# Routing half of the batches before, and half during, the expert products of two gated feed-forwards

### What is the reference?

```python
scores = sigmoid(x @ router_weight.T)                 # token x 16 experts
s_choice = scores + router_bias
sg = s_choice.reshape(T, 4, 4)                        # 4 groups of 4 experts
group_scores = top_k(sg, 2)[0].sum(-1)
gmask = the 2 best groups
masked = where(gmask, sg, NEG_INF)                    # layer 2: 0.0 instead
topk_idx = top_k(masked, 4)[1]
w = scores at topk_idx
combine = w / (w.sum(-1) + 1e-20) * 2.5               # layer 2: * 1.0
for e in range(16):
    out += combine[:, e] * ((silu(x @ w_gate[e].T) * (x @ w_up[e].T)) @ w_down[e].T)
x = x + out
```

### What was edited?

Batches 0 to 15 are routed in the first 12 ticks, in the same steps over half the batches. Batches 16 to 31 are routed in the same twelve steps, in every second tick from the nineteenth on. The scratch tiles of the routing hold 16 batches and serve both halves in turn. The first half waits for the scores of its 16 batches alone.

```diff
+        HB = B // 2
+        above, ties, place = m.sb("above", HB, E), m.sb("ties", HB, E), m.sb("place", HB, E)
+        first, best = m.sb("first", HB, E), m.sb("best", HB, 8)
+        group, grank, later = (m.sb(n, HB, G) for n in ("group", "grank", "later"))
...
-                def choose():
-                    dve.wait_ge(s_score, 2)
+                def of_half(tile, r):
+                    return tile[:, HB * r:HB * (r + 1), :]
+
+                def by_group(r):
+                    return of_half(choice, r).rearrange("p b (g k) -> p (b g) k", g=G)
+
+                def choose(r):
+                    dve.wait_ge(s_score, r + 1)
                     R.arrived(dve, f"g{kind}_bias")
-                    link(V.tensor_tensor(choice[:, :, :], score[:, :, :], bcast_mid(W["bias"][:, :], B), ALU.add))
+                    link(V.tensor_tensor(of_half(choice, r), of_half(score, r), bcast_mid(W["bias"][:, :], HB), ALU.add))
...
                 def best_of(b0, b1):
                     for b in range(b0, b1):
-                        V.max(best[:, b, :], choice[:, b, :]).then_inc(s_route, 1)
+                        V.max(best[:, b % HB, :], choice[:, b, :]).then_inc(s_route, 1)
...
-                def route(u, d, g):
-                    k = 2 * u + g
+                def route_step(r, k):
                     if k == 0:
-                        choose()
+                        choose(r)
                     elif k == 1:
-                        group_scores()
+                        group_scores(r)
                     elif k in (2, 3, 4):
                         group_rank(k - 2)
                     elif k == 5:
-                        keep_groups()
-                    elif k in (6, 7, 8, 9):
-                        best_of(8 * (k - 6), 8 * (k - 5))
+                        keep_groups(r)
+                    elif k in (6, 7):
+                        best_of(HB * r + 8 * (k - 6), HB * r + 8 * (k - 5))
+                    elif k == 8:
+                        against_fourth(r)
+                    elif k == 9:
+                        place_ties()
                     elif k == 10:
-                        against_fourth()
+                        keep_best()
                     elif k == 11:
-                        place_ties()
-                    elif k == 12:
-                        keep_best()
-                    elif k == 13:
-                        weights()
+                        weights(r)
+
+                def route(u, d, g):
+
+                    k = 2 * u + g
+                    if k < 12:
+                        route_step(0, k)
+                    elif k >= AHEAD + 2 and k % 2 == 0:
+                        route_step(1, (k - AHEAD - 2) // 2)
```

More of the change, by code:

```diff
@@ L1833, in phase_gated_ffn @@
         score, choice = m.sb("score", B, E), m.sb("choice", B, E)
-        above, ties, place = m.sb("above", B, E), m.sb("ties", B, E), m.sb("place", B, E)
-        first, best = m.sb("first", B, E), m.sb("best", B, 8)
-        group, grank, later = (m.sb(n, B, G) for n in ("group", "grank", "later"))
+        HB = B // 2
+        above, ties, place = m.sb("above", HB, E), m.sb("ties", HB, E), m.sb("place", HB, E)
+        first, best = m.sb("first", HB, E), m.sb("best", HB, 8)
+        group, grank, later = (m.sb(n, HB, G) for n in ("group", "grank", "later"))
         flat_ties, flat_above = (t[:, :, :].rearrange("p b e -> p (b e)") for t in (ties, above))
[L1839 to L1842, removed]
+        hi, lo = (flat_ties[:, n * 2 * HB * G:(n + 1) * 2 * HB * G].rearrange("p (b k) -> p b k", k=2) for n in range(2))
+        high_lo, low_hi = flat_above[:, 0:HB * G], flat_above[:, HB * G:2 * HB * G]
+        gtmp, gcnt = (flat_above[:, n * HB * G:(n + 1) * HB * G].rearrange("p (b g) -> p b g", g=G) for n in (2, 3))
+        n_above, total = m.sb("n_above", HB), m.sb("total", HB)
         combine = choice
@@ L1963, in _, with group_scores @@
                 rows = "p b e -> p (b e)"
-                c4 = choice[:, :, :].rearrange("p b (g k) -> p (b g) k", g=G)
-                pairs = choice[:, :, :].rearrange("p b (g k) -> p (b g) k", g=G)
                 gr = group[:, :, :].rearrange("p b g -> p (b g)")
-                def choose():
-                    dve.wait_ge(s_score, 2)
+                def of_half(tile, r):
[4 more added lines that the diff above has]
+                    dve.wait_ge(s_score, r + 1)
                     R.arrived(dve, f"g{kind}_bias")
-                    link(V.tensor_tensor(choice[:, :, :], score[:, :, :], bcast_mid(W["bias"][:, :], B), ALU.add))
-                def group_scores():
+                    link(V.tensor_tensor(of_half(choice, r), of_half(score, r), bcast_mid(W["bias"][:, :], HB), ALU.add))
+                def group_scores(r):
+                    pairs = by_group(r)
                     V.tensor_tensor(hi[:, :, :], pairs[:, :, 0:2], pairs[:, :, 2:4], ALU.max).then_inc(s_route, 1)
@@ L1994, in group_rank, with keep_groups @@
                     link(V.tensor_reduce(gcnt[:, :, e], gtmp[:, :, e + 1:], AX.X, ALU.add))
-                def keep_groups():
+                def keep_groups(r):
+                    c4 = by_group(r)
                     dve.wait_ge(s_made, G + 2)
@@ L2009, in best_of, with against_fourth @@
                     for b in range(b0, b1):
-                        V.max(best[:, b, :], choice[:, b, :]).then_inc(s_route, 1)
+                        V.max(best[:, b % HB, :], choice[:, b, :]).then_inc(s_route, 1)
                         link.k += 1
-                def against_fourth():
+                def against_fourth(r):
                     dve.wait_ge(s_route, link.k)
                     fourth = bcast_last(best[:, :, TOP - 1], E)
-                    V.tensor_tensor(above[:, :, :], choice[:, :, :], fourth, ALU.is_gt).then_inc(s_route, 1)
+                    V.tensor_tensor(above[:, :, :], of_half(choice, r), fourth, ALU.is_gt).then_inc(s_route, 1)
                     link.k += 1
-                    link(V.tensor_tensor(ties[:, :, :], choice[:, :, :], fourth, ALU.is_equal))
+                    link(V.tensor_tensor(ties[:, :, :], of_half(choice, r), fourth, ALU.is_equal))
                 def place_ties():
@@ L2031, in keep_best, with weights @@
                     link(V.tensor_tensor(place[:, :, :], place[:, :, :], above[:, :, :], ALU.add))
-                def weights():
-                    link(V.tensor_tensor(score[:, :, :], score[:, :, :], place[:, :, :], ALU.mult))
-                    link(V.tensor_reduce(total[:, :], score[:, :, :], AX.X, ALU.add))
+                def weights(r):
+                    picked = of_half(score, r)
+                    link(V.tensor_tensor(picked, picked, place[:, :, :], ALU.mult))
+                    link(V.tensor_reduce(total[:, :], picked, AX.X, ALU.add))
                     link(V.tensor_scalar(total[:, :], total[:, :], 1e-20, None, ALU.add))
@@ L2039, in weights @@
                         link(V.tensor_scalar(total[:, :], total[:, :], 2.5, None, ALU.mult))
-                    link(V.tensor_tensor(combine[:, :, :], score[:, :, :], bcast_last(total[:, :], E), ALU.mult))
-                def route(u, d, g):
-                    k = 2 * u + g
+                    link(V.tensor_tensor(of_half(combine, r), picked, bcast_last(total[:, :], E), ALU.mult))
+                def route_step(r, k):
                     if k == 0:
-                        choose()
+                        choose(r)
                     elif k == 1:
-                        group_scores()
+                        group_scores(r)
                     elif k in (2, 3, 4):
```

### What does the profiler show before the change?

How to read it: one execution, slowest core, us unless ns; L and a number is a source line. 1 busy time by engine, 2 the same in 40 slices (tenths; PEclk the granted TensorE clock), 3 DMA queues, 4 the chain that set the end, 5 groups by cost and what they waited for, 6 DMA issues and landing times. The chain is left out here.

```text
span 1879.6 us, 47573 instructions
## 1 busy us (share of the span) xinstructions
PE 1597.1 (85%) x14893; PEld 1275.7 (68%) x14893; DVE 1273.3 (68%) x3700; ACT 1044.8 (56%) x3515; POOL 878.7 (47%) x1004
## 2 busy tenths in 40 slices
PE   3884669999999994587499998899949899888999
PEld 1673448888888883577366666688936555556888
DVE  4787876666666664126488888766728899878555
ACT  2452127667767672354387786444437777763443
POOL 2675433333333332554466664333389888822220
PEclk8555559999999997799599999999968999999999
DMA  8441139990000001232000000000000000000000
GB/s 298 108 114 42 50 67 129 128 109 0 0 0 0 0 1 54 59 88 59 14 10 9 10 8 6 1 1 1 1 18 17 17 14 15 11 5 2 14 14 19
DMA packets 144735, 71.11 MB, mean 38 GB/s; under 512 B 62576, under 2 KB 135168, under 8 KB 144224
## 3 DMA queue, kind: packets, MB, share of 16 engines
q1 hardware_dynamic: 142112, 64.38, 17.3%
q0 software_dynamic: 2496, 5.13, 0.8%
HBM read 43.30 MB, written 26.18 MB: 37 GB/s over the span
## 5 line engine op out<-in xcount | busy, mean ns | idle before, releaser
L1331 ACT ACTIVATE a_prob<-psum,a_neg_max 128x128 f32<-128x128 f32 x1024 | 281.9, 423 | 36.3 <-DVE a_neg_max L1110 36.0
L955 ACT ACTIVATE a_prob<-psum,a_neg_max 128x128 f32<-128x128 f32 x512 | 180.8, 379 | 126.6 <-DVE a_neg_max L876 126.6
L1110 DVE TENSOR_REDUCE a_neg_max<-psum 128x4 f32<-128x512 f32 x256 | 164.1, 683 | 76.8 <-PE psum L1235 76.8
L1245 PE MATMUL psum<-ident,a_prob 128*128 128x128 f32 x1024 | 164.8, 285 | 35.0 <-DVE a_probT L1117 25.4
L932 POOL TENSOR_TENSOR a_prob<-a_prob,a_rden 128x512 f32<-128x512 f32 x128 | 130.3, 1036 | 124.7 <-DVE a_rden L914 124.7
L1079 POOL TENSOR_TENSOR a_qk_rstd<-a_qk_var,minus_half 128x32 f32<-128x32 f32 x32 | 173.9, 5435 | 29.6 <-DVE a_normed L1148 28.5
L1245 PEld LDWEIGHTS psum<-ident,a_prob 128*128 128x128 f32 x1024 | 114.7, 144 | 72.9 <-ACT a_prob L1331 34.9
L212 POOL TENSOR_TENSOR a_ln_rstd<-a_ln_var,minus_half 128x1 f32<-128x1 f32 x96 | 52.9, 551 | 219.7 <-DVE a_ln_var L207 219.7
L876 DVE TENSOR_REDUCE a_neg_max<-psum 128x4 f32<-128x512 f32 x128 | 82.5, 686 | 102.5 <-PE psum L791 98.9
L2075 DVE TENSOR_TENSOR mlp_wact<-mlp_act,mlp_choice 128x512 f32<-128x512 f32 x128 | 88.5, 692 | 92.4 <-PE psum L1877 91.9
L1915 ACT ACTIVATE mlp_sil<-psum 128x512 f32<-128x512 f32 x128 | 76.6, 598 | 117.7 <-DVE mlp_act L2068 88.0
(11 more groups left out here) (386 smaller groups left out, 4306.4 us busy)
## 6 DMA issues: line engine op xcount, KB each, us to landing
expert_rows<-a_zeros SPq DMA_DIRECT2D x16, 1088.0 KB, 15.2
m_mb<-running_max_rows SPq DMA_DIRECT2D x32, 256.0 KB, 3.4
f_w<-in_experts SPq DMA_DIRECT2D x64, 64.0 KB, 1.8
a_cv<-in_ctxT SPq DMA_DIRECT2D x64, 64.0 KB, 1.8
mlp_x_slot<-expert_rows SPq DMA_DIRECT2D x46, 64.5 KB, 1.9
mlp_w<-in_f_w1b SPq DMA_DIRECT2D x8, 258.0 KB, 4.3
X<-in_x SPq DMA_DIRECT2D x4, 512.0 KB, 6.3
ctxT<-in_ctxT SPq DMA_DIRECT2D x1, 2048.0 KB, 12.3
```

The lines of the kernel that those rows point to most:

```text
L955: ins = nc.scalar.activation(prob[:, h, odd, i * P:(i + 1) * P], R.bank[2 + odd][:, i * P:(i + 1) * P], ACT.Exp, bias=neg_max[:, odd, i:i ...
L1110: V.tensor_reduce(neg_max[:, q, :], sc, AX.X, ALU.max, negate=True).then_inc(s["maxed"], 1)
L1245: mm = T.transpose(R.bank[TURN_BANK][:, i * P:(i + 1) * P], prob[:, d, q, i * P:(i + 1) * P], R.ident[:, :])
L1331: ins = nc.scalar.activation(prob[:, d, q, i * P:(i + 1) * P], R.bank[2 + q][:, i * P:(i + 1) * P], ACT.Exp, bias=neg_max[:, q, i:i + 1])
```

### How long did it take before?

| | |
|---|---|
| time, median of 3 runs | 1878.78 us (1878.12 to 1882.38) |
| the profiled execution's own time, and its span | 1881.35 us, 1879.6 us |
| mean granted TensorE clock | 0.892 of full speed |
| busy share of PE, PEld, DVE, ACT, POOL | 85%, 68%, 68%, 56%, 47% |
| first and last `weigh` (L2075) of the two phases | 1211.2 us, 1871.8 us |
| routing starts (L1971) in layer 2, layer 3 | 1183.9 us, 1695.0 us |

### What did the forecast say?

VectorE's routing was taken to hold up TensorE at both gated starts, with about 8.9 us idle bounding the last phase's gain. 4.8 + 4.2 - 1.5 = 7.5 us saved gave 1871.5 us, range 1867 to 1877.

### Faster or slower?

About level: a run takes 0.33% more time than it did.

The kernel became slower, by 0.3%: 1884.15 us against 1878.12 us, medians of 20 runs each, ratio 1.0033 (95% interval 1.0025 to 1.0040). The forecast was 1871.5 us.

The account below looks back on a forecast made before the run.

Parts of the forecast that it names:

- the two starts: Start of both gated feed-forwards: halving the routing tiles gains 4.8 us in the last phase, 4.2 us in the other.
- The twelve steps with their multiplies: VectorE at the start of the last phase: halved routing steps plus multiplies take 20 us in place of 27.7.
- An operation over 256 elements instead of 512: Routing on VectorE: 0.41 us instead of 0.69, so an operation shrinks to about 60%, the smallest ones hardly.
- The step that failed: Second half's 12 steps, about 1.06 us each, moved into ticks bound by TensorE: 1.5 us back, only with a norm.
- 1.56 us of slack: Phase with a norm: normalisation ends at 1248.95, its transpose starts at 1250.51; second-half steps stand before the normalisation.
- three or four long steps: Second half, phase with a norm: only the steps near 2 us overrun the slack, by some 0.5 us each.
- The named way to a slower kernel: TensorE without slack waits out each late step: 25 us added against 9 saved, 1895 us; slower given 0.06.

### Why was the prediction wrong?

**The outcome.** The forecast was 7.5 us less: 9.0 from the two starts, 1.5 back for the second half. The kernel is 6.0 us slower because each routing step of the second half stands on VectorE right in front of the residual add (in layer 2 with the normalisation between). TensorE's next down product waits for that add, since all batches use one accumulator. Before the change the product started 0.48 us after the add's end in layer 2 and 0.74 us after it in layer 3. The stretch between the first transpose of weighed products and the last gate product (the middle of a phase), in which TensorE had no gap to speak of (55.00 of 55.00 us busy in a stretch of layer 3), grows by 8.1 us in layer 2 and 7.0 us in layer 3. That is more than the 4.1 us by which the stretch before it, from the first gate product on (the head), becomes shorter in each phase. With a second accumulator in the last phase, and the steps where the change put them, that phase's 7.0 us are gone.

**The gain of the head was nearly right.** The forecast was 4.8 us (layer 3) and 4.2 us (layer 2) from halving the routing that holds up the start; 4.1 us each were measured. The twelve steps with their multiplies were put at 20 us; from the first multiply to the one behind the last step it is 20.5 us (1694.5 to 1715.0). An operation over 256 elements instead of 512 was taken at 0.41 us from a row, and most of the routing's take 0.41 to 0.43 us. With the second half left unrouted, so that only the head's change acts, the kernel takes 1870.56 us, ratio 0.9946 to the kernel before.

The Trainium skill, VectorE: DVE Perf Modes, section "The TRN2 errata", has an fp32 `tensor_tensor` on N elements at (N+151)/0.96 ns, found exact there at 512 and 2048; an estimate from that page is 424 ns at 256 elements and 224 ns at 64. The traces agree: the routing's operations show 0.42 us and 0.22 us.

In the rows an operation on 128 elements takes 0.29 us and one on 64 elements 0.22 us, so halving it saves only a quarter.

**The step that failed: the cost of the second half, put at 1.5 us and measured at 15.1 us.** The forecast took the transpose of the normalised rows as the only reader behind a step, found 1.56 us of slack there, let three or four long steps overrun it in layer 2 alone, and gave layer 3, which has no norm, no loss at all. But each engine takes its instructions in program order, so a step delays every later operation on VectorE, and the residual add is among the first of them in both phases. In layer 2 the step that counts ties ends at 1265.02, the normalisation starts at 1265.06, the add at 1265.32 and the waiting down product at 1265.75. That product, of the next batch, comes before the transpose in TensorE's order and had a third of the forecast's slack in layer 2 (0.48 us) and half of it in layer 3 (0.74 us).

In layer 2 even the shortest steps overran it: a pair of ticks takes 5.54 us without a step and 5.84 us with a step of three operations on 32 elements, which is 0.5 us long (1227.53 to 1228.03). The step of 1.51 us that counts ties took 6.79 us: 1.25 us lost. That fits the step less 0.48 us of slack, plus the 0.24 us by which a down product behind a wait is longer (1.13 against 0.89 us): 1.27 us. In layer 3 the steps on 32 and 16 elements cost next to nothing (pairs of 5.46 to 5.48 us, 5.44 before the change); the four steps of 1.5 to 2.0 us make up 5.7 of the 7.0 us there. The steps themselves were not mis-sized: the twelve of layer 3 add up to 12.3 us, 1.0 us each, where 1.06 was forecast. What they could take without delaying TensorE was.

**It is the place and the single accumulator, not VectorE's time.** With the same twelve steps one tick later each, so that the residual add goes ahead of them and an idle wait for the transposes follows, the kernel takes 1872.93 us, ratio 0.9957: faster than before the change, and the middles are 123.0 and 120.5 us (122.1 and 120.1 before the change). With the steps left in their place and two PSUM banks in turn for the down product of the last phase, that phase's middle is 120.1 us again, while layer 2 keeps its loss, and the kernel takes 1875.12 us, ratio 0.9968. That the accumulator is the reason in layer 2 as well is argued from the same waits there, not shown by a run. VectorE was busy 36.06 of 55.00 us in a stretch of the last phase's middle in the slower kernel.

The Trainium skill, Perfetto Trace Analysis, section "Matmuls", says that "independent matmul groups should rotate through different PSUM banks" so that reading one overlaps the products of the next. The run with two banks in the last phase agrees: 7.0 us less in the middle, and 2.0 us less at the end of the phase.

**The named way to a slower kernel**, given a chance of 0.06, was that TensorE has no slack and waits out each late step in full, 25 us. It went that way with 15.1 us, through the wait for the residual add, which the forecast did not name. The trace before held both lines that show it, add and down product, 0.48 and 0.74 us apart.

What stays open: heads and middles account for 6.9 us in the profiles, beside 6.0 between the medians. The two profiled executions themselves differ by 2.8 us only (spans of 1879.6 and 1882.4 us), since the parts outside the two phases, the same code in both, were 4.2 us shorter in the one after. Of the time between the three edited kernels and the kernel before, 1.5 to 3.8 us lie outside these phases, in code that none of them edits. In the profiles the first gate product of layer 2 starts anywhere between 1178.0 and 1182.1 us, so part of it may be chance; that was not followed up. A second bank in layer 2, where the transpose for the next layer uses the other one, was not tried.

### What carries over to other kernels?

Before putting work into an idle engine, list what that engine issues next, up to the first operation that idled, and read for each the time from its end to the start of its reader on the bottleneck engine. In this kernel the smallest of these (0.48 and 0.74 us, less the 0.15 us by which a waiting product starts behind the add), and not the busy share, was the room there was. Work fitted in front of an operation that waits anyway; where the reader waits only for an accumulator to be read, a second bank gave the room too.

### What did the runs show of the hardware?

VectorE's operations hardly shrink below some tens of elements: the comparisons on 48, 32 and 16 elements took 0.20, 0.18 and 0.18 us in the second half's steps of the last phase. And the profile's wait is not the whole loss of a wait: 1.01 us before a down product went with a pair of ticks longer by 1.25 us.
